# Building a slot table with one-hot matmuls instead of scatters, and moving the norm of the last stage

### Which function is being tuned?

```python
x = x + _layernorm(attn(_layernorm(x), Wq, Wk, Wv, Wo, Wg, bg, Wog))
x = x + _layernorm(ffn(_layernorm(x), router_w, ..., sw2, sb2))
...
probs = softmax(xf @ router_w + router_b)
tw, ti = top_k(probs, 8)
tw = tw / sum(tw)
routed = sum over e of where(ti == e, tw, 0) * (silu(xf @ w1[e] + b1[e]) @ w2[e] + b2[e])
shared = sum over s of silu(xf @ sw1[s] + sb1[s]) @ sw2[s] + sb2[s]
return routed + shared
```

### What does the change do?

The token number of a slot is now found by matmuls. For each of the 128 columns of pairs (one pair on each of the 128 partitions), VectorE makes three one-hot matrices: one of the low 7 bits of the slot, one of the high bits times 128 less the partition's number, and one of the high bits times 128 * (31 - tile). TensorE adds up their products in one bank, so that element (low, high) holds 4096 less the token number, or 0 for an empty slot; one VectorE operation turns that into row numbers. The table in DRAM, its filling, the scatters and the reload go. The table's matmuls are spread over the last 16 of the places where TensorE's shared-expert work is interleaved with routing. Zeroing of the row buffers goes from VectorE to GpSimd, and the first expert weights are loaded ahead of the table. In the last stage the end of tile `ti-1` (norm, residual) runs after the second of the four groups of tile `ti`, where before it ran after all work of tile `ti`.

```diff
+NCOL = 256
+TU, NTU = 4, 3
+NU = 16 * TOPK // TU
+TSPOTS = 16
...
+    def table_units(n):
+
+        k = n - (NT + 6)
+        return range(NU * k // TSPOTS, NU * (k + 1) // TSPOTS) if 0 <= k < TSPOTS else range(0)
...
+    def pe_table(t, u):
+
+        t.wait_ge(u_h, 2 * TU * (u + 1))
+        t.wait_ge(u_l, TU * (u + 1))
+        if u == 0:
+            t.wait_ge(r_ex, NT)
+        for i in range(TU):
+            t.matmul(pb[2][:, 0:NCOL], ohl[u % NTU][:, i, :], oh1[u % NTU][:, i, :],
+                     start=(u == 0 and i == 0), stop=False)
+            mm = t.matmul(pb[2][:, 0:NCOL], ohl[u % NTU][:, i, :], oh2[u % NTU][:, i, :],
+                          start=False, stop=(u == NU - 1 and i == TU - 1))
+        mm.then_inc(u_p, 1)
...
@@ tensor_ffn
                 pe_spot(t, 6 + 4 * s + q)
+                for u in table_units(6 + 4 * s + q):
+                    pe_table(t, u)
                 pe_shared_y(t, 0, s, q // 2, q % 2)
...
@@ vector_ffn, in the loop over four quarters
-            v.scalar_tensor_tensor(tabidx[:, o], sl_lo[:, o], float(NHI), sl_hi[:, o],
-                                   ALU.mult, ALU.add).then_inc(r_sl, 1)
...
-        for i in range(NXG):
-            v.memset(xg[i][:, :, :], 0.0).then_inc(r_zero, 1)
-        v.wait_ge(d_tb, 16)
-        v.tensor_scalar(xtok[:, :], ptab[:, :, 0], NOTOK | (N_OWN - 1), None, ALU.bitwise_and).then_inc(r_tok, 1)
+            step(v.tensor_copy(lof[:, o], sl_lo[:, o]))
+            step(v.tensor_copy(hif[:, o], sl_hi[:, o]))
+            v.wait_ge(r_v, nv)
+            for u in range(32 * q // TU, 32 * (q + 1) // TU):
+                if u >= NTU:
+                    v.wait_ge(u_p, u - NTU + 1)
+                for i in range(TU):
+                    j = TU * u + i
+                    v.tensor_scalar(ohl[u % NTU][:, i, :], iotac[:, 0:128], lof[:, j:j + 1], None,
+                                    ALU.is_equal).then_inc(u_l, 1)
+                    v.tensor_scalar(oh1[u % NTU][:, i, :], iotac[:, :], hif[:, j:j + 1], prev[:, :],
+                                    ALU.is_equal, ALU.mult).then_inc(u_h, 1)
+                    v.tensor_scalar(oh2[u % NTU][:, i, :], iotac[:, :], hif[:, j:j + 1],
+                                    float(128 * (31 - j // TOPK)), ALU.is_equal, ALU.mult).then_inc(u_h, 1)
+        v.wait_ge(u_p, NU)
+        v.tensor_scalar(xtok[:, :], pb[2][:, 0:NCOL], -1.0, 4096.0, ALU.mult, ALU.add).then_inc(r_tok, 1)
...
@@ last stage of vector_ffn
                 v.wait_ge(z_yt, n + 1)
+                if g == 1 and ti:
+                    vec_end(v, ti - 1)
...
-            if ti:
-                vec_end(v, ti - 1)
...
@@ sync_ffn
-        y.wait_ge(d_sc, 16 * NT * TOPK)
-        y.dma_start(out=ptab[:, :, :].rearrange("p n c -> p (n c)"), in_=tab2[:, :]).then_inc(d_tb, 16)
...
@@ pool_ffn
-        for q in range(4):
-            g.wait_ge(r_sl, q + 1)
-            for j in range(32 * q, 32 * q + 32):
-                g.indirect_dma_start(out=tab[:, :], out_offset=bass.IndirectOffsetOnAxis(ap=tabidx[:, j:j + 1], axis=0),
-                                     in_=vals[:, (j // TOPK) * REC:(j // TOPK + 1) * REC], in_offset=None,
-                                     bounds_check=last["t"], oob_is_err=False).then_inc(d_sc, 16)
-        g.wait_ge(r_zero, 1 + NXG)
+        for i in range(3):
+            g.memset(xg[i][:, :, :], 0.0).then_inc(r_zero, 1)
         g.wait_ge(r_wi, 1)
...
         for b in range(NWR):
-            pool_rows(g, b, last)
             pool_weights(g, b, last)
-        for b in range(NWR, NXG):
+        g.wait_ge(r_tok, 1)
+        g.wait_ge(r_zero, 4)
+        for b in range(3):
+            pool_rows(g, b, last)
+        g.wait_ge(u_p, NU)
+        for i in range(3, NXG):
+            g.memset(xg[i][:, :, :], 0.0).then_inc(r_zero, 1)
+        g.wait_ge(r_zero, 1 + NXG)
+        for b in range(3, NXG):
             pool_rows(g, b, last)
```

More of the change, by code:

```diff
@@ L28 @@
 NB = (N_OWN * TOPK - NE) // BT + NE
-NHI = NB * BT // 128
+NCOL = 256
+TU, NTU = 4, 3
+NU = 16 * TOPK // TU
+TSPOTS = 16
 NWR, NXG, NYT = 3, 6, 5
-NFC, NGC = 12, 4
+NFC, NGC = 13, 4
 NWS, NMC = 3, 9
-NOTOK = 1 << 20
-REC = 16
 def build_program():
@@ L78, in build_program @@
     c_mhalf = din("c_mhalf", [128, 1])
-    c_vals = din("c_vals", [128, NT * REC], U32)
-    c_tab = din("c_tab", [128, NHI * REC], U32)
+    c_iotac = din("c_iotac", [128, NCOL], BF16)
+    c_prev = din("c_prev", [128, 1])
     wbf = nc.dram_tensor("wbf", [NE * 128, 4096], BF16, kind="Internal").ap()
@@ L83, in build_program @@
     wstd = nc.dram_tensor("wstd", [12 * 128, 2048], BF16, kind="Internal").ap()
-    tab = nc.dram_tensor("tab", [128 * NHI, REC], U32, kind="Internal").ap()
     ys0 = nc.dram_tensor("ys0", [N_OWN, D], F32, kind="Internal").ap()
@@ L95, in build_program @@
     yslot4 = yslot.rearrange("(b j p) n -> p b j n", p=128, j=2)
-    tab2 = tab.rearrange("(p n) o -> p (n o)", p=128)
     wx3 = wx.rearrange("(e p) (a n) -> e p a n", p=128, a=2)
@@ L189, in build_program @@
     mhalf = sb(ffn, "mhalf", [128, 1], F32)
-    vals = sb(ffn, "vals", [128, NT * REC], U32)
+    iotac = sb(ffn, "iotac", [128, NCOL], BF16)
+    prev = sb(ffn, "prev", [128, 1], F32)
     rw_sb = sb(ffn, "rw_sb", [128, 8, NE], BF16)
@@ L207, in build_program @@
     sl_hi = sb(ffn, "sl_hi", [128, NT * TOPK], U32)
-    tabidx = sb(ffn, "tabidx", [128, NT * TOPK], U32)
-    xtok = sb(ffn, "xtok", [128, NHI], U32)
+    lof = sb(ffn, "lof", [128, NT * TOPK], F32)
+    hif = sb(ffn, "hif", [128, NT * TOPK], F32)
+    xtok = sb(ffn, "xtok", [128, NCOL], U32)
     widx = sb(ffn, "widx", [128, 128], U32)
@@ L249, in build_program @@
     hT = [sb(blk, f"hT{i}", [128, 2, BT], BF16) for i in range(2)]
+    tb = ExitStack()
+    ohl = [sb(tb, f"ohl{i}", [128, TU, 128], BF16) for i in range(NTU)]
+    oh1 = [sb(tb, f"oh1_{i}", [128, TU, NCOL], BF16) for i in range(NTU)]
+    oh2 = [sb(tb, f"oh2_{i}", [128, TU, NCOL], BF16) for i in range(NTU)]
+    tb.close()
     xg += [sb(blk, f"xg{i}", [128, 2, D], BF16) for i in range(3, NXG)]
-    blk.close()
-    ptab = sb(blk, "ptab", [128, NHI, REC], U32)
     blk.close()
@@ L272, in build_program @@
     n_st, n_mv, n_ln, n_rs, n_nm, n_y, n_x1 = (sem("n_" + n) for n in ("st", "mv", "ln", "rs", "nm", "y", "x1"))
-    d_tz = sem("d_tz")
     d_pc = [sem(f"d_pc{i}") for i in range(4)]
@@ L280, in build_program @@
     d_ya = [sem(f"d_ya{i}") for i in range(2)]
-    d_sc, d_tb = sem("d_sc"), sem("d_tb")
+    u_l, u_h, u_p = sem("u_l"), sem("u_h"), sem("u_p")
     d_w = [sem(f"d_w{i}") for i in range(NWR)]
@@ L290, in build_program @@
         sem("r_" + n) for n in ("zero", "v", "mv", "ve", "rs", "xl", "tr", "fm", "lg", "nm", "ex", "m", "rk", "rkc"))
-    r_c1, r_nb, r_c2, r_ohf, r_c3, r_sl, r_wi, r_tok = (
-        sem("r_" + n) for n in ("c1", "nb", "c2", "ohf", "c3", "sl", "wi", "tok"))
+    r_c1, r_nb, r_c2, r_ohf, r_c3, r_wi, r_tok = (
+        sem("r_" + n) for n in ("c1", "nb", "c2", "ohf", "c3", "wi", "tok"))
     h_p, h_e, ya_p, ya_e = sem("h_p"), sem("h_e"), sem("ya_p"), sem("ya_e")
@@ L1074, in vector_ffn @@
         for q in range(4):
+            if q == 1:
+                v.wait_ge(r_c3, 1)
+                step(v.tensor_scalar(widx[:, :], pb[3][:, 0:128], 128.0, pcol[:, :], ALU.mult, ALU.add))
+                v.tensor_copy(b1blk[:, :, :], pb[3][:, 128:384].rearrange("p (a n) -> p a n", a=2)).then_inc(r_wi, 1)
             step(v.tensor_tensor(rank[:, 4 * q:4 * q + 4, :], rank[:, 4 * q:4 * q + 4, :],
@@ L1509, in sync_mixer @@
             sp_pair(y, p)
-        y.dma_start(out=tab2[:, :], in_=c_tab[:, :]).then_inc(d_tz, 16)
         y.wait_ge(d_sl, 16 * 12)
@@ L1545, in sync_ffn @@
         for dst, src in ((U128, c_U128), (ones128, c_ones128), (iota64f, c_iota64f), (iotab, c_iotab), (thr, c_thr),
-                         (Us64, c_Us64), (Ui64, c_Ui64), (pcol, c_pcol), (mhalf, c_mhalf), (vals, c_vals), (b1_sb, b1)):
+                         (Us64, c_Us64), (Ui64, c_Ui64), (pcol, c_pcol), (mhalf, c_mhalf), (iotac, c_iotac),
+                         (prev, c_prev), (b1_sb, b1)):
             y.dma_start(out=dst[:, :], in_=src[:, :]).then_inc(d_fc, 16)
@@ L1639, in pool_ffn @@
         last = {}
-        for name, n in (("w", NE * 128), ("x", N_OWN), ("t", 128 * NHI), ("y", NB * BT)):
+        for name, n in (("w", NE * 128), ("x", N_OWN), ("y", NB * BT)):
             last[name] = es.enter_context(g.register("last_" + name))
@@ L1656, in pool_ffn @@
             pool_expert(g, NPP + 3 * NT // 2 + n)
-        g.wait_ge(d_tz, 16)
-        for q in range(4):
-            g.wait_ge(r_sl, q + 1)
-            for j in range(32 * q, 32 * q + 32):
-                g.indirect_dma_start(out=tab[:, :], out_offset=bass.IndirectOffsetOnAxis(ap=tabidx[:, j:j + 1], axis=0),
-                                     in_=vals[:, (j // TOPK) * REC:(j // TOPK + 1) * REC], in_offset=None,
```

(23 more changed lines are left out.)

### What did one profiled run look like?

The page is one execution under the profiler, slowest core; times in us unless marked ns, Lnnn a source line. Parts: engine busy times, 40 slices in busy tenths (PEclk is TensorE's granted clock), DMA queues, the critical chain, the costliest instruction groups (busy, mean ns, idle before and its releaser), DMA issues.

```text
span 3306.0 us, 45561 instructions; the slowest of 8 cores (3156.8 to 3306.0 us)
## 1 busy us (share of the span) xinstructions
PE 2251.9 (68%) x15568; PEld 1423.6 (43%) x15568; DVE 1118.3 (34%) x2272; ACT 926.9 (28%) x1660; POOL 781.6 (24%) x808
## 2 busy tenths in 40 slices
PE   4889988888888830777116755556666668877773
PEld 2444446555556510444003433334444445644441
DVE  3454431323232221322110122223333234435766
ACT  3232224444444410442002222222222224421110
POOL 0000000000000011103561133333333335434553
PEclk9999999999999975899557877777878889988886
DMA  7999967545554479870002498988889884557776
GB/s 142 152 144 164 162 98 161 136 136 153 153 147 134 122 142 152 140 128 22 11 25 100 141 253 262 260 251 293 283 295 302 288 291 181 184 205 254 256 245 209
DMA packets 178978, 593.34 MB, mean 179 GB/s; under 512 B 35414, under 2 KB 62806, under 8 KB 164006
## 3 DMA queue, kind: packets, MB, share of 16 engines
q0 software_dynamic: 98720, 305.55, 42.4%
q1 hardware_dynamic: 77734, 276.50, 25.4%
q10 hardware_dynamic: 2304, 8.39, 0.6%
HBM read 591.09 MB, written 239.06 MB: 251 GB/s over the span
## 4 chain that ended last, share of the span: by engine, by line
PE 42%; DMA 31%; DVE 9%; issue 7%; another core or an unknown queue 6%; ACT 3%; SPq 1%; DVEq 0%; POOL 0%; ACTq 0%; POOLq 0%
DMA wr<-wbf,widx 17%; PE pb L746 7%; PE pb L394 5%; DVE sacc L1133 5%; PE pb L761 5%; DMA wst<-wstd 4%; DMA xin<-x_pre 4%; PE pb L696 4%; PE pb L717 4%; PE pb L547 3%; PE pb L433 3%; PE pb L443 3%; DMA x1b<-x_sp 3%; DMA sacc<-ys 2%
## 5 line engine op out<-in xcount | busy, mean ns | idle before, releaser
L746 PE MATMUL pb<-xT,wr 128*128 128x256 bf16 x2032 | 327.7, 330 | 360.7 <-DMA wr<-wbf,widx 342.2
L1119 DVE COPY ysb<-pb 128x512 f32<-128x512 f32 x381 | 245.4, 687 | 649.9 <-PE pb L761 624.3
L746 PEld LDWEIGHTS pb<-xT,wr 128*128 128x128 bf16 x2032 | 229.1, 116 | 430.6 <-issue 371.5
L696 PE MATMUL pb<-x1ln_fm,sw_sb 128*128 128x256 bf16 x2048 | 258.0, 284 | 222.3 <-issue 119.8
L717 PE MATMUL pb<-sw_sb,hsh 128*128 128x512 bf16 x1024 | 277.6, 433 | 89.4 <-DVE sacc L1143 89.3
L696 PEld LDWEIGHTS pb<-x1ln_fm,sw_sb 128*128 128x128 bf16 x2048 | 197.3, 101 | 282.2 <-issue 239.4
L1587 POOL DMA_DIRECT2D wbf<-wx x64 | 33.3, 521 | 1108.4 <-DVE kdo L912 587.6
L1617 POOL DMA_INDIRECT wr<-wbf,widx x127 | 126.5, 996 | 695.5 <-PE pb L761 570.1
L1626 POOL DMA_INDIRECT xg<-x1s,xtok x254 | 253.8, 999 | 80.4 <-issue 80.4
L761 PE MATMUL pb<-wr,hT 128*128 128x512 bf16 x1016 | 271.1, 415 | 0.8 <-issue 0.8
L1462 ACT ACTIVATE hT<-pb,b1blk 128x256 bf16<-128x256 f32 x254 | 106.7, 471 | 538.4 <-PE pb L746 477.0
(11 more groups left out here) (185 smaller groups left out, 2918.2 us busy)
## 6 DMA issues: line engine op xcount, KB each, us to landing
yslot<-ysb SPq DMA_DIRECT2D x127, 1024.0 KB
wbf<-wx POOLq DMA_DIRECT2D x64, 1024.0 KB, 15.0
wst<-wstd SPq DMA_DIRECT2D x96, 512.0 KB, 5.7
xin<-x_pre SPq DMA_DIRECT2D x24, 1024.0 KB, 17.1
sw_sb<-sw POOLq DMA_DIRECT2D x16, 1024.0 KB, 28.6
xin<-x_own SPq DMA_DIRECT2D x8, 1024.0 KB, 7.8
xres<-x_own SPq DMA_DIRECT2D x16, 512.0 KB, 7.4
x_sp<-y_sb SPq DMA_DIRECT2D x16, 512.0 KB, 8.1
```

The lines of the kernel that those rows point to most:

```text
L696: mm = t.matmul(pb[4 + c % 2][:, 0:ST], sw1_sb[:, kc, c * 128:(c + 1) * 128], x1ln_fm[:, kc, s * ST:(s + 1) * ST], start=(kc == 0), stop=( ...
L746: mm = t.matmul(pb[2 + b % 2][:, hc * BT:(hc + 1) * BT], wr[b % NWR][:, kc * EH + hc * 128:kc * EH + hc * 128 + 128], xT[b % 2][:, kc, :], ...
L1119: v.tensor_copy(ysb[b % 2][:, q // 2, (q % 2) * 512:(q % 2) * 512 + 512], pb[4 + q][:, :]).then_inc(b_ye, 1)
```

### How long did it take before?

| quantity | value |
|---|---|
| median of 3 runs | 3318.71 us (3297.93 to 3442.52) |
| the profiled execution's own time | 3307.57 us |
| its span (core 3, the slowest) | 3306.0 us |
| spans of cores 0, 1, 2 | 3262.6, 3267.6, 3280.0 us |
| spans of cores 4 to 7 | 3160.3, 3156.8, 3167.3, 3162.1 us |
| busy on core 3: PE / DVE / ACT / POOL | 68% / 34% / 28% / 24% |
| first and last scatter start, core 3 | 1538.2 and 1728.1 us |
| first and last scatter start, core 5 | 1540.9 and 1702.5 us |
| block stage, first and last start of its first matmuls, core 3 | 1858.3 and 2900.0 us |
| the same, core 5 | 1726.5 and 2759.1 us |

### What was expected?

Scatters and reload were taken to delay the blocks, weight loads to bound the block stage, a reload wait the last stage. Core 5: 3157 - 32 - 62 = 3063; core 3: 3306 - 160 - 62 = 3084; forecast 3078 us, range 3020 to 3150.

### What happened to the run time?

The edit saved 6.5% of the run time.

The changed kernel takes 3093.0 us, median of 4 runs (3082.74 to 3099.97), against 3308.32 us before (4 runs); the ratio is 0.9347, with a 95% interval of 0.9274 to 0.9419. The profiled execution took 3099.97 us, and its slowest core is core 1. In some executions of several of these kernels four or more cores ran at a mean clock of 0.75 to 0.82 instead of 0.84 to 0.88 and took longer, so times given without a remark are of executions without such cores.

What follows compares the result with a forecast made beforehand.

Steps and rivals of the forecast that it cites:

- The blocks begin near 1692 us on all cores, 160 us earlier on the slow die and 32 on the other: End of routed preparation: without scatters and reload, blocks start near 1692 us everywhere, 32 us earlier on core 5, 160 on core 3.
- Cause of the slow stretch: instruction streams starved by thousands of small scattered writes: Shared-expert work on core 3, TensorE working 38 of 224 us: inferred that small scattered writes in flight starve instruction streams.
- 256 matmuls cost TensorE 30 to 42 us: Routed preparation: the table's added matmuls, priced at the mean of core 5's dense stretch, 30 to 42 us.
- 384 one-hots cost VectorE 75 to 105 us, nearly hidden: Routed preparation: one-hot operations at 200 to 270 ns each, 75 to 105 us, nearly fitting beside TensorE's 150 us.
- The last stage gains 62 us: Last stage: moving the norm into the next tile hides VectorE's 83 us reload wait; gathers and DMA queues leave 62 us.
- The block stage stays: Block stage, between routed preparation and last stage: bound by weight loads, so its time was expected unchanged.

### Why was the prediction right, and where its terms were off?

The main cause of the measured outcome is that the scatters are gone. GpSimd's back-to-back indirect DMAs had slowed the engines of one die while that die still had 110 us of matmuls to do, so its blocks began at 1853 us instead of 1720. This is shown from both sides. With the scatters held back until the matmuls were done, TensorE was busy at least 102 of the 111 us from 1541 us on all 8 cores, where the slow die before had been busy 22 to 31. With the scatters added to the changed kernel, their result unused, one die fell back to 61 to 77 of 111 us and began its blocks at 1825 to 1853 us, while the other began at 1734 to 1747; the time was 3230.03 us instead of 3093.0.

- *The blocks begin near 1692 us on all cores, 160 us earlier on the slow die and 32 on the other.* They began at 1674 to 1706 us on the eight cores: at 1693.8 on core 3, the slowest before, which is 159 us earlier; at 1704.7 on core 1, the slowest after; and at 1687.9 on core 5, 31 us earlier. This step held. In the profile before, the slow die was that of cores 0 to 3; on the chip of most experiments it was that of cores 4 to 7.
- *Cause of the slow stretch: instruction streams starved by thousands of small scattered writes.* That the scatters cause it is shown. That they are writes and small is not what counts: added to the changed kernel, 128 gathers of 64-byte rows left the cores of one die busy 59 to 73 of 111 us, and scatters of 1024-byte rows 62 to 75, like the 64-byte scatters. This half of the step failed. That instruction streams are starved was not shown, and the cause stays open. For it speaks that single matmuls within chains that wait for nothing started 0.7 to 4.4 us apart. Against late instruction transfers speaks that with the scatters added those of 16.4 KB took 1.0 us on a core of the slowed die and 1.3 on one of the other, and that none was under way on the former while its matmuls came singly for 40 us; a delay at another place of the instruction's way is not ruled out.
- *256 matmuls cost TensorE 30 to 42 us.* In the timeline of the kernel after they start 0.11 us apart, so they take 28 us. The price was there, 2 us under the range. The 42 came from the mean of a stretch (111 us for 679 matmuls) that also holds matmuls of 512 columns, where these have 256; the 30 had no working.
- *384 one-hots cost VectorE 75 to 105 us, nearly hidden.* They took 113.3 us (254, 346 and 285 ns each), a little more, and TensorE waited 1.4 us for them. Hidden they were.
- *The last stage gains 62 us.* It gained 52 us on core 3, 54 on core 5 and 45 from the slowest core before to the slowest after; this is the term that was mis-sized, by 8 to 17 us. The reload was not hidden: the idle time before the sums that it ended went from 83 to 113 us over the eight cores to 27 to 45. Closing the gaps filled the DMA queues, from 0.77 to 0.96 of their time, and a reload in the chain of waits then took 8 to 12 us instead of 4 to 7. That the norm's move did it is shown by each half of the change run by itself: with the table alone the stage took 364 to 390 us on the eight cores and the kernel 3151.4, with the norm alone 309 to 324 and the kernel 3226 to 3249. That fuller queues are what lengthens a reload is argued from the two going together (a share of 0.90 and 8.6 to 13.0 us with the norm alone).
- *The block stage stays.* It did. From the start of the blocks to the last stage the median of the eight cores was 1047.8 us before and 1049.6 after, and core 3 went from 1072.4 to 1070.4. The 14.5 us between the slowest core before and the slowest after are a difference of two cores.

Sum against sum: for core 3, 160 + 62 + 0 = 222 us were forecast, and 158.9 + 51.6 + 2.0 = 212.5 us came. From slowest core to slowest core it was 148.0 + 45.3 + 14.5 = 207.8 us, as another core was now the slowest. The sum for core 3 gave 3084 us and the forecast was put at 3078, 6 us under it without a reason. The two halves add up: 3151.4 us with the table alone less 3093.0 is 58 us, and the norm alone gave 48 to 70 against the kernel before on its chip.

The width of a one-hot hardly matters. The Trainium skill, page "VectorE: DVE Perf Modes", section "Side-by-side: where the cycles go for N=2048 bf16", counts four 16-bit elements per cycle and some 158 fixed cycles at 0.96 GHz; by that an operation of 256 columns is estimated at 231 ns. The trace has 285 ns for 256 columns and 254 for 128 (the second with one arithmetic step fewer). The growth of 31 ns for 128 elements agrees with four per cycle, and the fixed part is some 55 ns longer than on the page; the measurement decides.

For the open cause, one rule bears on it. The Trainium skill, page "Runtime: NRT & Kernel Launch", section "Instruction fetch mechanics", says that an engine's instructions are streamed in blocks of 16 KiB over a DMA queue of its own. The size agrees with one instruction queue of the profile after (137 packets and 2.24 MB, 16.4 KB each) and is twice that of the other (87 packets and 0.71 MB, 8.2 KB each). That the indirect DMAs delay such transfers is not shown by any run here, and the durations above speak against it.

### What carries over to other kernels?

Look at every core, and at both dies, before pricing a stretch: a run of indirect DMAs from GpSimd kept TensorE waiting for 72 us on a core of the die that was not slowed, and started the blocks another 133 us later on one of the die that was, in engines that had nothing to do with it. Where such a run can't be moved to a time when the other engines are idle, matmuls with one-hot matrices can take its place, here for 28 us of a dense TensorE and 113 us of a VectorE that had room. Before a wait for a DMA is hidden, check the DMA share: with 0.77 of it taken here, the transfer that was moved off the path took 8 to 12 us instead of 4 to 7, and 27 to 45 us of wait stayed.

### What did the runs show of the hardware?

The engines of only one die were slowed, always the same one on each of the two chips of the experiments, in every run with a mean clock of 0.84 or more and with back-to-back indirect DMAs beside busy engines; with the indirect DMAs alone (held back) both dies went at the same pace. GpSimd itself was not slowed, its scatter took 0.98 us on either die. VectorE on core 3 of the kernel before, each instruction of which waits for one of its predecessors, shows the pace best:

```profile
1606.74 0.28 DVE L1081 SCALAR_TENSOR_TENSOR junk<-iota64f,i8f,rank 128x64 f32<-128x64 f32 x1 [2.65 <-issue]
1606.95 0.08 DVE L1081 DVE_READ_ACCUMULATOR junk<-iota64f,i8f,rank 128x1 f32 x1
1609.65 0.28 DVE L1081 SCALAR_TENSOR_TENSOR junk<-iota64f,i8f,rank 128x64 f32<-128x64 f32 x1 [2.62 <-remote]
```

On core 5 the same instructions start 0.21 us apart. With the scatters added to the kernel after, the single matmuls of core 5 between 1578 and 1604 us start 0.73, 1.45, 2.19, 2.91 or 4.37 us apart, which are whole multiples of about 0.73 us; what sets this step was not found. The block stage issues gathers of rows and weights too, 381 in 1030 us and so one every 2.7 us instead of 1.25, and there the dies differ little: 1010 to 1039 us from first to last transpose on cores 0 to 3 before, 1012 to 1033 on cores 4 to 7. Whether the spacing is what spares it, or what the engines do there, was not tried.
